# Row maximum ahead of moments, weight means summed by TensorE, key sums turned by a masked product, down mean pieces beside J

### Which function is being tuned?

```python
xn = layernorm(x)                              # x: (16, 2048, 1024) f32
q, k, v = xn @ Wq, xn @ Wk, xn @ Wv
gq = sum_s(q * softmax(q / 32))                # over the 1024 columns, summed over 2048 rows
p  = gq * k
gk = sum_s(p * softmax(p / 32))
attn = q + (gk * v) @ Wr
# ternary weights: round(w / mean|w|) clipped to -1..1; rows of activations rounded to 8 bits
gate = silu(bitlinear(xn, w_gate)); up = bitlinear(xn, w_up)     # 1024 -> 4096
ffn  = bitlinear(gate * up, w_down)                              # 4096 -> 1024
y = x + attn + ffn
```

### What does the change do?

- In the query rounds, VectorE takes the row maximum of a finished tile before the moments of a later tile; the odd tile's moments, which wait for ScalarE, come after the first weighting. ScalarE's order is changed to match, and TensorE turns tiles three ahead in place of four.
- The 128 partial sums of a weight are split by VectorE into three bf16 columns and summed to all partitions by one matmul with ones; the round trips through DRAM are gone.
- The summed key row, already the same on all partitions, is multiplied by the identity and reduced to a column by VectorE; the row's transfers are gone.
- 20 of the 32 mean pieces of w_down are summed by ScalarE beside J, the other 12 one per unit from unit 16 (before: 32, three per unit).
- The reads of spilled blocks are issued from ScalarE's queue in place of SyncE's, with four semaphores in place of two.

```diff
+DS_J = 20
...
-            def spread_total(w):
-                sp.wait_ge(wt_done.h, w + 1)
-                wt_stored.up(sp.dma_start(out=wt_d[w].rearrange("(p o) -> p o", o=1), in_=wtot(w)), 16)
-                sp.wait_ge(wt_stored.h, 16 * (w + 1))
-                if w:
-                    sp.wait_ge(wscale_done.h, w)
-                wt_loaded.up(sp.dma_start(out=wbc[:], in_=wt_d[w].partition_broadcast(128)), 16)
-
-            def turn_gk(b):
-                sp.wait_ge(gk_row.h, 4 * b + 4)
-                for q in range(4):
-                    gk_stored.up(sp.dma_start(out=gk_d[b:b + 1, q * 256:(q + 1) * 256],
-                                              in_=gkr[32 * q:32 * q + 1, :]), 16)
-                sp.wait_ge(gk_stored.h, 64 * (b + 1))
-                gk_loaded.up(sp.dma_start(out=gkcol(b), in_=gk_d[b].rearrange("(k p) -> p k", p=128),
-                                          allow_slow_non_contiguous=True), 16)
...
             for r in range(-3, 16):
+                todo = list(range(nsum, nsum + GSUM.get(r, 0) + USUM.get(r, 0)))
+                nsum += len(todo)
+                if r >= 0:
+                    expo(2 * r)
+                    if r + 2 <= NP:
+                        keep_xnT(2 * r + 3)
+                if r == -1:
+                    for t in range(2):
+                        keep_xnT(t)
                 if r + 3 < NP:
                     odd_stat(r + 3)
-                for k in range(2):
-                    if r == -1:
-                        keep_xnT(2 * k)
-                        keep_xnT(2 * k + 1)
-                    if r >= 0:
-                        if r == 8 and k == 1:
-                            evac(0)
-                        expo(2 * r + k)
-                        if r + 2 < NP:
-                            keep_xnT(2 * r + 4 + k)
-                    if k == 0 and r + 3 < NP:
-                        ln_exp(r + 3)
+                for j in todo[:1]:
+                    sum_piece(j)
+                if r == 8:
+                    evac(0)
+                if r >= 0:
+                    expo(2 * r + 1)
+                    if r + 2 < NP:
+                        keep_xnT(2 * r + 4)
+                if r == -1:
+                    keep_xnT(2)
+                if r + 3 < NP:
+                    ln_exp(r + 3)
...
+            def dsum_tile(j):
+                return dsum[j % 3] if j < DS_J else dsum_g[j % 2]
+
+            def dsum_load(j):
+                if j < 3:
+                    a.wait_ge(qt1.h, 14 if j < 2 else 16)
+                at(a, ds_summed, j - 2 if j < DS_J else j - 1)
+                ws_loaded[j % 3].up(a.dma_start(
+                    out=dsum_tile(j), in_=wd_h[j // 2][:, (j % 2) * D:(j % 2 + 1) * D]), 16)
+
+            def dsum_piece(j):
+                a.wait_ge(ws_loaded[j % 3].h, 16 * ((22 if j % 3 == 0 else 21) + j // 3 + 1))
+                ds_summed.up(a.activation(dsum_tile(j), dsum_tile(j), AF.Abs, accum_out=wsum[2][:, j:j + 1]))
+
+            for j in range(3):
+                dsum_load(j)
+            for j in range(DS_J):
+                dsum_piece(j)
+                if j + 3 < DS_J:
+                    dsum_load(j + 3)
...
+            def load_back(k):
+                p, c = k // 2, k % 2
+                a.wait_ge(h_spilled[c].h, 16 * (p + 1))
+                h_free(a, H_OF[("old", p, c)])
+                h_back[k % 4].up(a.dma_start(out=hbuf[H_SLOT[H_OF[("old", p, c)]]], in_=h_d[2 * p + c]), 16)
...
+                if NS < u <= 2 * NS:
+                    load_back(u - NS - 1)
+                if u == NS + 1:
+                    a.wait_ge(qt4.h, 32)
+                    dsum_load(DS_J)
+                    dsum_load(DS_J + 1)
...
+                j = DS_J + u - NS - 2
+                if DS_J <= j < 32:
+                    dsum_piece(j)
+                    if j + 2 < 32:
+                        dsum_load(j + 2)
...
+            def odd_moments(r):
                 v.wait_ge(ostat.h, 2 * r + 2)
+                v.wait_ge(bn_step.h, 5 * r + 3)
                 bn_step.up(v.tensor_scalar(mvp(r)[:, 1, 0:1], osum(r), 1.0 / D, None, ALU.mult))
...
+            def split_total(w):
+
+                part, rest_, tot = wpart[w], wrest[w], wtot(w)
+                v.wait_ge(wt_done.h, w + 1)
+                if w == 0:
+                    v.wait_ge(ostat.h, 2 * NP)
+                for i in range(3):
+                    wt_split.up(v.tensor_scalar(part[:, i:i + 1], tot, 1.0, None, ALU.mult))
+                    if i < 2:
+                        v.wait_ge(wt_split.h, 5 * w + 2 * i + 1)
+                        wt_split.up(v.tensor_tensor(rest_[:, i:i + 1], tot, part[:, i:i + 1], ALU.subtract))
+                        v.wait_ge(wt_split.h, 5 * w + 2 * i + 2)
+                        tot = rest_[:, i:i + 1]
+
             def mean(w):
-                v.wait_ge(wt_loaded.h, 16 * (w + 1))
-                wm_step.up(v.reduce_sum(wmean(w), wbc[:], axis=AX.X))
+                v.wait_ge(wt_spread.h, w + 1)
+                wm_step.up(v.reduce_sum(wmean(w), (P[2] if w == 0 else PS)[:, 0:3], axis=AX.X))
                 v.wait_ge(wm_step.h, 2 * w + 1)
                 wm_step.up(v.tensor_scalar(wmean(w), wmean(w), 1.0 / (D * I), 1e-5, ALU.mult, ALU.max))
                 v.wait_ge(wm_step.h, 2 * w + 2)
                 wscale_done.up(v.reciprocal(wscale(w), wmean(w)))
+
+            def key_column(b):
+
+                v.wait_ge(sum_done.h, 48 + 16 * b)
+                if b:
+                    v.wait_ge(w2_done.h, 64)
+                d3 = gkd[b].rearrange("p (k n) -> p k n", n=128)
+                gk_diag.up(v.tensor_tensor(d3, PS.rearrange("p (k n) -> p k n", n=128),
+                                           ident[:].unsqueeze(1).broadcast_to([128, 8, 128]), ALU.mult))
+                v.wait_ge(gk_diag.h, b + 1)
+                gk_done.up(v.reduce_sum(gkcol(b), d3, axis=AX.X))
...
             for r in range(-3, 16):
+                if r >= 0:
+                    soft_max(2 * r)
                 if r + 3 < NP:
                     even_stat(r + 3)
                 if r >= 0:
-                    soft_max(2 * r)
+                    soft_weight(2 * r)
+                if r + 3 < NP:
+                    odd_moments(r + 3)
+                if r >= 0:
+                    soft_max(2 * r + 1)
                 if 0 <= r + 2 < NP:
                     row_max(r + 2)
                 if r >= 0:
-                    soft_weight(2 * r)
-                if r >= 0:
-                    soft_max(2 * r + 1)
+                    soft_weight(2 * r + 1)
                 if r + 3 < NP:
                     neg_bias(r + 3)
-                if r >= 0:
-                    soft_weight(2 * r + 1)
                 if r == 12:
                     total(0, ws_summed, 32)
+                    split_total(0)
                 if r == 14:
                     mean(0)
             for r in range(16, 32):
                 soft_max(2 * r)
+                if r == 25:
+                    mean(1)
                 if r > 16:
                     soft_weight(2 * r - 1)
-                if r == 26:
-                    mean(1)
                 soft_max(2 * r + 1)
                 soft_weight(2 * r)
                 if r == 24:
                     total(1, ws_summed, 64)
+                    split_total(1)
+                    key_column(0)
...
+            def spread_total(w):
+                te.wait_ge(wt_split.h, 5 * (w + 1))
+                if w == 0:
+                    te.wait_ge(xnT_done.h, NT)
+                if w == 1:
+                    te.wait_ge(gk_diag.h, 1)
+                if w == 2:
+                    te.wait_ge(ad12.h, 2 * (NS + 16))
+                wt_spread.up(te.matmul((P[2] if w == 0 else PS)[:, 0:3], ones[:], wpart[w][:, 0:3],
+                                       start=True, stop=True, skip_group_check=True))
...
-                    te.wait_ge(gk_row.h, 4)
+                    spread_total(1)
+                    te.wait_ge(wm_step.h, 3)
...
+                if i == NT - 3:
+                    spread_total(0)
...
-                if i + 4 < NT:
-                    turn(i + 4)
+                if i + 3 < NT:
+                    turn(i + 3)
...
+                if u == NS + 16:
+                    spread_total(2)
+                    te.wait_ge(wm_step.h, 5)
```

More of the change, by code:

```diff
@@ L99, in build_nc @@
     J_d = nc.dram_tensor("J_d", [2, 8, 128, D], BF16, kind="Internal").ap()
-    wt_d = nc.dram_tensor("wt_d", [3, 128], F32, kind="Internal").ap()
     h_d = nc.dram_tensor("h_d", [NS, 128, 2048], F32, kind="Internal").ap()
-    gk_d = nc.dram_tensor("gk_d", [2, D], F32, kind="Internal").ap()
     def sb(name, shape, dtype, off_kb):
@@ L155, in build_nc @@
     junk = sb("junk", [128, D], BF16, 18.0)
-    gkr = sb("gkr", [128, 256], F32, 18.0)
+    wpart = ring("wpart", 3, 4, BF16, 18.25)
+    wrest = ring("wrest", 3, 4, F32, 18.3125)
+    gkd = [sb("gkd0", [128, D], F32, 128.0), sb("gkd1", [128, D], F32, 180.0)]
```

(58 more changed lines are left out.)

### What did one profiled run look like?

How to read it: one execution, slowest core, us unless ns; L and a number is a source line. 1 busy time by engine, 2 the same in 40 slices (tenths; PEclk the granted TensorE clock), 3 DMA queues, 4 the chain that set the end, 5 groups by cost and what they waited for, 6 DMA issues and landing times.

```text
span 2077.2 us, 27047 instructions; the slowest of 8 cores (2038.3 to 2077.2 us)
## 1 busy us (share of the span) xinstructions
PE 1704.9 (82%) x7552; PEld 744.4 (36%) x7552; DVE 1216.3 (59%) x1470; ACT 764.7 (37%) x1228; POOL 925.9 (45%) x693
## 2 busy tenths in 40 slices
PE   2466676766798898877879999999966899999998
PEld 1223332322343343333334444444422344444443
DVE  3555665948558997444557777777732334434343
ACT  5555544644124554544434444455410000000000
POOL 4345546506025763776868888888732000000000
PEclk9777778988899999999989999999988999999999
DMA  7877649976234653879633333333398665655671
GB/s 238 249 200 205 192 88 307 285 140 232 80 101 154 187 175 93 236 232 216 175 83 110 110 110 110 110 110 109 92 280 171 154 162 146 149 143 147 147 159 65
DMA packets 300435, 334.92 MB, mean 161 GB/s; under 512 B 193016, under 2 KB 240512, under 8 KB 289664
## 3 DMA queue, kind: packets, MB, share of 16 engines
q1 hardware_dynamic: 268032, 236.70, 42.5%
q10 hardware_dynamic: 32256, 96.48, 17.0%
HBM read 194.19 MB, written 93.33 MB: 138 GB/s over the span
## 4 chain that ended last, share of the span: by engine, by line
PE 40%; DMA 17%; DVE 14%; issue 11%; SPq 6%; ACT 6%; POOL 5%; ACTq 1%; DVEq 1%; POOLq 0%
PE P L1374 19%; PE P L1436 14%; DMA hq_d<-hq 6%; SPq L553 4%; PE P L1444 3%; DMA hqT<-hq_d 3%; PE P L1362 3%; DVE Wall L937 2%; DMA xnT_d<-xnTr 2%; DVE Wall L940 2%; ACT sst L621 2%; POOL hq L1263 2%; DVE G L1040 1%; DMA gk_d<-gkr 1%; DMA wcst<-wk 1%
## 5 line engine op out<-in xcount | busy, mean ns | idle before, releaser
L1374 PE MATMUL P<-Wall,Sg 128*128 128x512 fp8e4 x2048 | 479.4, 386 | 55.0 <-DVE G L1040 53.3
L1374 PE MATMUL P<-Wall,xiT 128*128 128x512 fp8e4 x1536 | 368.9, 388 | 67.0 <-ACT U L749 61.9
L1246 POOL TENSOR_TENSOR hbuf<-hbuf,G 128x512 f32<-128x512 f32 x192 | 255.3, 1334 | 241.2 <-ACT G L753 239.6
L1374 PEld LDWEIGHTS P<-Wall,Sg 128*128 128x128 f16 x2048 | 200.2, 99 | 318.2 <-issue 96.9
L749 ACT COPY U<-P 128x512 f32<-128x512 f32 x384 | 210.8, 585 | 163.7 <-PE P L1374 100.1
L753 ACT ACTIVATE G<-G,late 128x512 f32<-128x512 f32 x192 | 139.6, 727 | 320.5 <-DVE G L1040 320.5
L1374 PEld LDWEIGHTS P<-Wall,xiT 128*128 128x128 f16 x1536 | 150.2, 99 | 262.8 <-issue 94.6
L1436 PE MATMUL P<-WD,Sd 128*128 128x512 fp8e4 x1024 | 234.4, 382 | 8.6 <-ACT V L838 5.6
L838 ACT COPY V<-P 128x512 f32<-128x512 f32 x48 | 28.1, 586 | 506.8 <-PE P L1436 500.1
L1436 PE MATMUL P<-WD,hqT 128*128 128x512 fp8e4 x768 | 176.9, 388 | 30.6 <-DMA hqT<-hq_d 29.7
L1263 POOL TENSOR_SCALAR hq<-hbuf 128x1024 f16<-128x1024 f32 x128 | 151.3, 1196 | 103.7 <-DMA hq_d<-hq 103.5
(11 more groups left out here) (103 smaller groups left out, 2010.1 us busy)
## 6 DMA issues: line engine op xcount, KB each, us to landing
hq_d<-hq SPq DMA_DIRECT2D x128, 256.0 KB, 3.6
xbuf<-x SPq DMA_DIRECT2D x32, 512.0 KB, 8.9
sst<-wg ACTq DMA_DIRECT2D x32, 512.0 KB, 7.0
sst<-wu ACTq DMA_DIRECT2D x32, 512.0 KB, 9.1
qst<-wg SPq DMA_DIRECT2D x16, 1024.0 KB, 9.4
qst<-wu SPq DMA_DIRECT2D x16, 1024.0 KB, 7.4
dsum<-wd ACTq DMA_DIRECT2D x32, 512.0 KB, 6.9
dst<-wd SPq DMA_DIRECT2D x16, 1024.0 KB, 4.9
```

What stands on the lines that cost most here:

```text
L1246: m.up(g.tensor_tensor(h, h, gt, ALU.mult))
L1374: last = te.matmul(ps, lhs[kb], wslot(w, c, kb, s), start=(fresh and kb == 0), stop=(kb == 3), skip_group_check=True)
```

### How long did it take before?

| what | value |
|---|---|
| three runs | 2072.5, 2152.2, 2182.2 us |
| profiled execution | 2078.8 us (span 2077.2 us on core 5; 2038.3 to 2077.2 us over the cores) |
| TensorE matmul busy | 1704.9 us, 82% |
| VectorE / GpSimd / ScalarE busy | 59% / 45% / 37% |
| granted TensorE clock, mean | 0.927 |
| query stage, key stage | about 0 to 315, 315 to 528 us |
| J stage, gate and up, down | about 528 to 594, 598 to 1540, then to the end |

### What did the forecast say?

TensorE at full rate was taken to bound neither stage touched most; in the query stage engines pass each other small results. Terms 35+10+22+8+28-5 sum to 98 us off 2072.5, about 1975 us, range 1930 to 2050.

### Did it help?

The kernel now needs 4.0% less time.

The changed kernel took 1996.5 us (median of four runs, 1987.6 to 2004.5). Its ratio to the kernel before is 0.9604 (95% interval 0.9565 to 0.9642), or 82 us. Taken from the lowest run before, 2072.5 us, from which the prediction counted, the difference is 76 us. Two of the four runs before were slow ones, with a lower clock on part of the cores; the ratio leaves them out.

A forecast was written before the change was run, and what follows sets the result against it.

The forecast's parts named there:

- The order of the query rounds: Query stage: row maximum and first weighting move ahead of VectorE's 89.3 us wait before the odd tile's moments; 35 us gained.
- The first mean off SyncE's queue: While queries are made: the first mean no longer holds SyncE's queue through two transfers; about 10 us gained.
- The second mean and the first key row: Masked product and one-column matmuls replace 17.4 us of VectorE and GpSimd's 62.6 us wait for a weight block; 22 us gained.
- The third mean: Its round trip, 1033.75 to 1041.81 between its two transfers, goes; 8 us gained.
- Relief of the units with reloads: Gate stage: 20 of 32 mean pieces leave and reloads no longer block the stores; 28 us gained over some 180.
- Pieces spilling past J: The 20 pieces land beside J, where transfers are at 0.41; some may spill past it, 5 us lost.
- The strongest way to no gain: Query stage limited by transfers, reloads hold up ScalarE's copies, 20 pieces stretch J by 30 us; leaves 2075 us.

### Why was the prediction right, and which terms were mis-sized?

The kernel became 4% faster for two reasons, each shown by a run. First, VectorE no longer stands in the query rounds before the odd tile's moments with a finished query tile behind it. The new order of VectorE and ScalarE, with TensorE turning three tiles ahead, put alone into the kernel before, ended the query stage at 284.4 us, the same as in the changed kernel (284.6) and 34 us earlier than before (318.2). With the old order put back into the changed kernel it ended at 316.5 us. Second, and of the same size, the weight means and the key sums no longer go through DRAM on SyncE's queue. The three stretches that stood behind or around these trips became 37.0 us shorter: 6.6 us from VectorE's 32nd weighted tile (the end of the query stage) to its 48th, 23.1 us from there to J's first block, 7.3 us from the 28th to the 36th of the gate and up units. With the trips put back into the changed kernel the span was 53.8 us longer (2035.1 against 1981.3 us). The units with reloads (the 15th to the 28th) became 22.3 us shorter, mostly because down-mean pieces left them, and J, beside which the pieces now run, 14.5 us longer.

The prediction was 1975 us, and 1996.5 us was measured, within its range of 1930 to 2050. Of a forecast gain of 98 us, 82 came by the ratio and by the spans. The rest of the distance lies in the start: the prediction subtracted from the lowest run before, 2072.5 us, while the ratio puts the time that belongs beside the measured median at 2078.8 us. Point by point:

- **The order of the query rounds, forecast 35 us: right.** 34 us by the order alone, with VectorE's wait for ScalarE's sums down from 89.3 to 37.8 us. That a finished tile stood behind this wait can be read in the kernel before, in 52 to 76 us, where TensorE's product of a tile ended at 63.30 us and its row maximum (L909) began at 75.26 us, after the wait at L881:

```profile
58.13 5.17 PE L1342 MATMUL P<-Wq,xnTr 128*128 128x512 bf16 x16
...
74.40 0.15 DVE L881 TENSOR_SCALAR small<-small 128x1 f32<-128x1 f32 x1 [11.62 <-ACT junk L593]
...
75.26 1.22 DVE L909 TENSOR_REDUCE small<-P 128x1 f32<-128x1024 f32 x1 [0.18 <-DVE small L886]
```

Over the whole stage a finished tile stood there for 62.7 of the 89.3 us, by the end of its last matmul in the same trace. That only part of the wait would turn into time was forecast and came so; how large a part, 35 us, rested on no row, so that it fits is in part luck. Whether VectorE's order, ScalarE's order or the shorter lead of TensorE's turning made it was not tried apart. TensorE's granted clock in 200 to 250 us rose from 0.73 to 0.83 beside the gain, between its levels of 1.2 and 2.4 GHz, with TensorE's busy time up from 32.9 to 36.6 of 50 us; how much of the 34 us is the clock's was not measured apart. In the Trainium skill, page "TensorE: Matmul & The Clock Gate", section "Architectural detail: the array is 16× 32×32, not 1× 128×128", VectorE's queue is a strict FIFO; the trace agrees, in that the wait of 11.62 us above held a row maximum whose tile had been done since 63.30 us.
- **The first mean off SyncE's queue, forecast 10 us: 6.6 us** from the 32nd to the 48th weighted tile between the two kernels, 9.0 us when the trip was put back. The forecast rested on no row, and it took for independent what is not: this stretch took 105.4 us before, 104.4 us with the trips gone but the old order kept, 107.5 us with the new order but the trips kept, and 98.8 us only with both.
- **The second mean and the first key row, forecast 22 us: right.** 23.1 us from the 48th weighted tile to J's first block, and 22.2 us when the trips were put back. GpSimd's longest wait for a weight block went from 62.6 to 19.3 us, and came back to 61.1 us with the trips. That wait had two causes of nearly the same length. The block, which stood behind the mean's store in SyncE's order, landed at 466.4 us; the scale that GpSimd needs with it came at 460.07 us, 29.7 us after the last sum. On the chip the way from sum to scale took 5.7 us, so 24 us of this path are gone, close to the 23.1 us of the stretch. The prediction named the block and VectorE's wait for the broadcast, but not that GpSimd needs the scale from that broadcast as well as the block.
- **The third mean, forecast 8 us: 7.3 us** between the kernels, from the 28th to the 36th unit. Put back into the changed kernel it cost 13.6 us; there the trip started one unit later than before and one ahead of its use, and VectorE stood 10.1 us for the broadcast.
- **Relief of the units with reloads, forecast 28 us from pieces that leave and from reloads that no longer block the stores: mis-sized, 22.3 us.** The first half was right: with all down-mean pieces back in the units they took 232.6 us against 209.0. The second half was wrong: with the reloads back on SyncE's queue these units took 199.1 us, 9.9 us less. Without the reloads' new queue the relief would have been 32.2 us (231.3 to 199.1), more than the forecast; the new queue took 9.9 us of it. With all pieces in the units the new queue gave nothing either (232.6 against 231.3 us).
- **Pieces spilling past J, forecast 5 us lost: the largest miss, 14.5 us lost.** J's stores are 256 KB each with only two buffers. The prediction looked at the mean share of the transfers (0.41) and at whether ScalarE would finish in time. It missed that SyncE's queue puts the turned loads and a 1 MB block into J's middle, and that a J store issued among them and the pieces took 19.5 us to land, so that VectorE had no buffer for 17.36 us. With 8 pieces beside J the stage took 52.2 us, with none 51.1, with 20 62.8. With none it was still 3 us longer than the 48.3 us of before. The second key column now stands in this stage; whether it makes the 3 us was not tried.

The terms are not independent. The order was worth 31.2 us alone and 41.6 us when taken out of the changed kernel. The largest single pieces of that difference are 5.6 us from the 32nd to the 48th weighted tile and 4.9 us in J, whose length with 20 pieces beside it varied from 63 to 72 us over the four kernels that had them. The strongest way to no gain that the prediction named had three parts. A query stage limited by its transfers did not come: they ran at 0.68 share after against 0.72 before, in 200 to 250 us. ScalarE's copies held up by reloads that wait for GpSimd's buffer came in small, 2.1 to 9.7 us on every core. J stretched by 30 us came by about half, 14.5 us. By the prediction's own terms this way ends at 2063 us (1975 + 35 + 28 + 25); the other 12 us of its 2075 it priced from no row.

### What carries over to other kernels?

When an engine waits early in its program for another engine's side product, look at what lies finished behind that wait; reordering program text alone gave 34 us here, where the sum of the waits was 89 us. A small round trip through DRAM can cost far more than its bytes say when the queues are busy: here 29.7 us from a sum to its scale, against 5.7 us on the chip, and three mean trips and two key rows together 54 us. Price both who waits for the value and what stands behind the trip in its queue, and where TensorE and VectorE can spread the value, keep it on the chip. Before moving loads into a stage with a low mean transfer share, look at when that stage's own stores and bursts are due, and how many buffers its stores have.

### What did the runs show of the hardware that was not expected?

- A store of 128 floats from SyncE's queue and the dependent broadcast load behind it were issued 8.06 us apart at the third mean before; 7.94 us of them passed until the store had landed. In the Trainium skill, page "DMA: Bandwidth & Descriptors", section "Anatomy of one DMA — SWDGE (gpsimd) path", the fixed cost of a transfer that GpSimd issues is about 2.0 us; carried over to SyncE's queue, as an estimate, a dependent pair would start about 2 us apart. The trace differs, and its 8.06 us decide for this kernel; what filled the other 6 us was not tried.
- A 256 KB store took 2.0 us in J with no pieces beside it, 2.2 us with eight and 5.0 us with twenty, by the median; the 1 MB weight block there took 6.9 us before and 18.2 us with twenty.
- With the 1 MB reloads on ScalarE's queue the units with reloads took 209.0 us, and with the reloads on SyncE's queue, which carries the stores, 199.1 us. The longer time was seen on all eight cores (203.3 to 219.0 against 198.5 to 203.0 us), though ScalarE was busy under half of the time there. ScalarE's copies stood 2.1 to 9.7 us behind the reloads' wait for a buffer that GpSimd frees.
